# First unit's splits ahead of the masks, its value steps ahead of its scores, late constants on POOL in six pieces

## What was changed

The first unit's splits run ahead of the scaling and parting of the masks, which move into the loop (slot 15 of iteration -2). Unit 1 is rounded five slots later. The second value step of unit 0 moves from between the scores (slot 4 of iteration -1) to slot 12 of iteration -2. One stack fill goes from the SP queue to the ACT queue. The late constants are prepared by POOL in six pieces in iteration 2 instead of by DVE in one at the end of iteration 1, with waits of their own.

```diff
--- before.py
+++ after.py
@@ -34,9 +34,11 @@
 
 
 LOADS_AT = (-1, 0, 1, 2)
-LATE_AT = 1
-SECOND_ROUND = 5 - 3 * CHUNKS
+LATE_AT = 2
+LATE_STEPS = {CHUNKS * LATE_AT + slot: n for n, slot in enumerate((0, 1, 3, 4, 7, 8))}
+SECOND_ROUND = 10 - 3 * CHUNKS
 FIRST_FILL_AT = 11 - 2 * CHUNKS
+MASKS_AT = 15 - 2 * CHUNKS
 BIAS_AT, BIAS_BEFORE = CHUNKS * 4 + 9, 4 * 4 + 1
 MHA1_WEIGHTS = (2, 3, 4)
 
@@ -72,7 +74,7 @@
         round=14 - 3 * CHUNKS,
         first_score=[1, 1, 3, 3, 4, 5, 6, 6, 7, 8, 9, 11, 12, 14, 15, 16],
         first_work=[((11,), 'values', 2, 0),
-                    ((4,), 'values', 1, 1),
+                    ((12,), 'values', 2, 1),
                     ((3,), 'max', 0, 1),
                     ((5,), 'turn_y', -1, 2),
                     ((7,), 'project', 2, 0),
@@ -502,7 +504,9 @@
     SCALED, IDENT_R, PARTED = 2, 3, 5
     c["masks_scaled"], c["masks_parted"] = SCALED, PARTED
     l0_rows_in, late_in, late_done, bvwo = sem("l0_rows_in"), sem("late_in"), sem("late_done"), sem("bv_times_wo")
-    wo_in = sem("wo_in")
+    wo_in, bias_rows = sem("wo_in"), sem("bias_rows")
+    PAD_SCALED, PAD_REST, PAD_PARTED, BV_WIDE, MASKS1_SCALED, LATE_DONE = 2, 4, 6, 10, 12, 14
+    c["late_done_at"], c["masks1_scaled"] = LATE_DONE, MASKS1_SCALED
     late_loads = [(mask1[:, :], io["mask1"][0, 0]), (mask1t[:, :], io["mask1_t"]), (pad[0:NB, :], io["mask2"][:, 0, 0, :])]
     late_loads += [(t[:, :], io[n].partition_broadcast(P)) for n, t in rows.items()]
     late_loads += [(t[:, :], io[f"{m}_{n}"]) for n, ts in (("bq", bq), ("bk", bk), ("bv", bv)) for m, t in ts.items()]
@@ -543,7 +547,7 @@
 
     def store_pad(sp):
 
-        sp.wait_ge(late_done, 10)
+        sp.wait_ge(late_done, PAD_PARTED)
         sp.dma_start(io["mask2_parts"].rearrange("t b m -> b t m"), pad_parts[0:NB, :, :]).then_inc(c["mask2_stored"], 16)
 
     def make_ident(pool):
@@ -579,6 +583,9 @@
         dve.wait_ge(masks_in, 16 * 2)
         for t in (mask0, mask0t):
             nc.vector.tensor_scalar(t[:], t[:], MASKED, None, ALU.mult).then_inc(masks_ready, 1)
+
+    def part_masks(dve):
+
         nc.vector.tensor_copy(ident_r[:, :], ident[:, :]).then_inc(masks_ready, 1)
         dve.wait_ge(masks_ready, SCALED)
         nc.vector.tensor_copy(mask0t_parts[:, 0, :, :], mask0t[:, :, :]).then_inc(masks_ready, 1)
@@ -586,30 +593,36 @@
         nc.vector.tensor_tensor(mask0t_parts[:, 1, :, :], mask0t[:, :, :], mask0t_parts[:, 0, :, :], ALU.subtract
                                 ).then_inc(masks_ready, 1)
 
-    def prepare_late(dve):
-
-        dve.wait_ge(late_in, 16 * len(late_loads))
-        nc.vector.tensor_scalar(pad[:], pad[:], MASKED, None, ALU.mult).then_inc(late_done, 1)
-        nc.vector.memset(bvw[:], 1.0).then_inc(late_done, 1)
-        for t in (mask1, mask1t):
-            nc.vector.tensor_scalar(t[:], t[:], MASKED, None, ALU.mult)
-        for m in bq:
-            nc.vector.tensor_scalar(bq[m][:, :], bq[m][:, :], float(D) ** -0.5, None, ALU.mult)
-        dve.wait_ge(late_done, 2)
-        nc.vector.tensor_copy(pad_parts[:, 0, :], upper(pad[:, :])).then_inc(late_done, 1)
-        nc.vector.tensor_tensor(pad_rest[:, :], pad[:, :], upper(pad[:, :]), ALU.subtract).then_inc(late_done, 1)
-        for i, m in enumerate(("mha1", "mha2")):
-            for kt in range(2):
-                nc.vector.tensor_scalar(bvw[:, 2 * i + kt, :], bvw[:, 2 * i + kt, :], bv[m][:, kt:kt + 1],
-                                        None, ALU.mult).then_inc(late_done, 1)
-        dve.wait_ge(late_done, 4)
-        nc.vector.tensor_copy(pad_parts[:, 1, :], upper(pad_rest[:, :])).then_inc(late_done, 1)
-        nc.vector.tensor_tensor(pad_parts[:, 2, :], pad_rest[:, :], upper(pad_rest[:, :]), ALU.subtract
-                                ).then_inc(late_done, 1)
+    def prepare_late(pool, n):
+
+        if n == 0:
+            pool.wait_ge(late_in, 16 * len(late_loads))
+            nc.gpsimd.tensor_scalar(pad[:], pad[:], MASKED, None, ALU.mult).then_inc(late_done, 1)
+            nc.gpsimd.memset(bvw[:], 1.0).then_inc(late_done, 1)
+        elif n == 1:
+            pool.wait_ge(late_done, PAD_SCALED)
+            nc.gpsimd.tensor_copy(pad_parts[:, 0, :], upper(pad[:, :])).then_inc(late_done, 1)
+            nc.gpsimd.tensor_tensor(pad_rest[:, :], pad[:, :], upper(pad[:, :]), ALU.subtract).then_inc(late_done, 1)
+        elif n == 2:
+            pool.wait_ge(late_done, PAD_REST)
+            nc.gpsimd.tensor_copy(pad_parts[:, 1, :], upper(pad_rest[:, :])).then_inc(late_done, 1)
+            nc.gpsimd.tensor_tensor(pad_parts[:, 2, :], pad_rest[:, :], upper(pad_rest[:, :]), ALU.subtract
+                                    ).then_inc(late_done, 1)
+        elif n == 3:
+            for i, m in enumerate(("mha1", "mha2")):
+                for kt in range(2):
+                    nc.gpsimd.tensor_scalar(bvw[:, 2 * i + kt, :], bvw[:, 2 * i + kt, :], bv[m][:, kt:kt + 1],
+                                            None, ALU.mult).then_inc(late_done, 1)
+        elif n == 4:
+            for t in (mask1, mask1t):
+                nc.gpsimd.tensor_scalar(t[:], t[:], MASKED, None, ALU.mult).then_inc(late_done, 1)
+        else:
+            for m in bq:
+                nc.gpsimd.tensor_scalar(bq[m][:, :], bq[m][:, :], float(D) ** -0.5, None, ALU.mult).then_inc(late_done, 1)
 
     def turn_bias(pe, bank):
 
-        pe.wait_ge(late_done, 8)
+        pe.wait_ge(late_done, BV_WIDE)
         pe.wait_ge(wo_in, 16 * 2)
         for i, wo in enumerate((mha1_wo, mha2_wo_early)):
             for kt in range(2):
@@ -619,17 +632,18 @@
 
     def add_bias(dve, bank):
 
+        dve.wait_ge(late_in, 16 * len(late_loads))
         nc.vector.tensor_tensor(rows["ln2_b"][:, :], rows["ln2_b"][:, :], rows["ffn_b2"][:, :], ALU.add)
         nc.vector.tensor_tensor(rows["ln1_b"][:, :], rows["ln1_b"][:, :], rows["mha2_bo"][:, :], ALU.add
-                                ).then_inc(late_done, 1)
+                                ).then_inc(bias_rows, 1)
         dve.wait_ge(bvwo, 1)
-        dve.wait_ge(late_done, 11)
+        dve.wait_ge(bias_rows, 1)
         for i, n in enumerate(("mha1_bo", "ln1_b")):
             ins = nc.vector.tensor_tensor(rows[n][:, :], rows[n][:, :], bank[:, i * L:(i + 1) * L], ALU.add)
         ins.then_inc(c["bias_added"], 1)
 
     c["setup"] = dict(load_taps=load_taps, store_pad=store_pad, make_ident=make_ident, expand_taps=expand_taps,
-                      prepare_masks=prepare_masks, prepare_late=prepare_late, turn_bias=turn_bias, add_bias=add_bias)
+                      prepare_masks=prepare_masks, part_masks=part_masks, prepare_late=prepare_late, turn_bias=turn_bias, add_bias=add_bias)
     c["loads"] = list(zip((-2, *LOADS_AT), (load_masks, load_l0_rows, load_late(0), load_late(1), load_weights)))
     c["load_mha2_weights"] = load_mha2_weights
     c["l0_rows_loads"] = len(l0_rows)
@@ -889,8 +903,7 @@
                 fill_slot(sp, u, 5, (0,))
                 sp.wait_ge(first_hi, 2)
                 fill_slot(sp, u, 0, (0, 1))
-                for s in (3, 5):
-                    fill_slot(sp, u, s, (1,))
+                fill_slot(sp, u, 3, (1,))
                 sp.wait_ge(split_done, 2)
                 fill_slot(sp, u, 2, (1,))
 
@@ -1283,6 +1296,8 @@
                         act.wait_ge(stack_in[u.par][half], filled(units[u.u - 2], half))
                 args = {"scale": p.SCALE if side == 0 else 1.0}
                 if not p.conv:
+                    if u.u == mha1.first and i == 0:
+                        act.wait_ge(c["late_done"], c["late_done_at"])
                     args["bias"] = ((c["bq"], c["bk"])[side])[("", "mha1", "mha2")[p.index]][:, g:g + 1]
                 if u.u == 0:
                     nc.scalar.activation(parts[:, u.par, i, HI, :], bank[:, :], ACT.Identity, **args).then_inc(first_hi, 1)
@@ -1294,6 +1309,8 @@
 
             def fill_first_rest(u):
 
+                act.wait_ge(first_hi, 2)
+                fill_slot(act, u, 5, (1,))
                 act.wait_ge(mid_done, 2)
                 fill_slot(act, u, 1, (1,))
                 fill_slot(act, u, 4, (0, 1))
@@ -1515,6 +1532,8 @@
                 j, h0 = p.SCO[i]
                 if u.u == 0 and i == 0 and piece == 0:
                     dve.wait_ge(c["masks_ready"], c["masks_scaled"])
+                if u.u == mha1.first and i == 0 and piece == 0:
+                    dve.wait_ge(c["late_done"], c["masks1_scaled"])
                 if piece == 0:
                     if i % 8 == 0 and u.u:
                         dve.wait_ge(work_mm, banks.count(units[u.u - 1], "max", i // 8))
@@ -1646,10 +1665,12 @@
             rest_of_first_c()
             weight_low(0, 1)
             c["setup"]["expand_taps"](dve, "v")
-            c["setup"]["prepare_masks"](dve)
             for t in iterations:
                 for slot in range(CHUNKS):
                     now = CHUNKS * t + slot
+                    if now == MASKS_AT:
```

(6 more changed lines are left out.)

## What the kernel has to compute

```python
def layer0(q, k, mask, wq, wk, wv, gamma, beta):      # H = 8 heads, q = x, k = v = ctx, [B, 128, 256]
    qh, kh, vh = (grouped_conv3(t, w) for t, w in ((q, wq), (k, wk), (k, wv)))   # reflect padding
    scores = einsum('bhdl,bhdm->bhlm', qh, kh) / sqrt(8) - 1e9 * mask
    o = einsum('bhlm,bhdm->blhd', softmax(scores), vh)
    return swapaxes(layernorm(o + swapaxes(q, 1, 2)) * gamma + beta, 1, 2)

def layer1(x, enc, look_ahead_mask, padding_mask, ...):   # 16 heads of 16, width 256, DFF 1024
    out1 = layernorm(x + mha(x, x, x, look_ahead_mask, mha1...)) * ln1_g + ln1_b
    out2 = layernorm(out1 + mha(enc, enc, out1, padding_mask, mha2...)) * ln2_g + ln2_b
    return layernorm(out2 + relu(out2 @ ffn_w1 + ffn_b1) @ ffn_w2 + ffn_b2) * ln3_g + ln3_b
# mha: logits = qh @ kh.T / sqrt(16) + mask * -1e9; softmax; @ vh; @ wo + bo
```

## Baseline

| what | value |
|---|---|
| median (3 runs) | 614.28 us |
| profiled execution, its own time | 614.68 us |
| span of its slowest core (all cores 605.0 to 612.9) | 612.9 us |
| PE, DVE, ACT, POOL busy | 87%, 77%, 65%, 57% |
| 20 to 25 us: PE busy, granted clock | 1.02 us, 0.79 |
| 25 to 40 us: PE busy, granted clock | 10.10 us, 0.50 |
| 80 to 100 us: PE, DVE, POOL busy, granted clock | 15.43, 18.00, 13.53 us, 0.86 |

### One profiled run, no edit

The page is one execution under the profiler, slowest core; times in us unless marked ns, Lnnn a source line. Parts: engine busy times, 40 slices in busy tenths (PEclk is TensorE's granted clock), DMA queues, the critical chain, the costliest instruction groups (busy, mean ns, idle before and its releaser), DMA issues.

```text
span 612.9 us, 16415 instructions; the slowest of 8 cores (605.0 to 612.9 us)
## 1 busy us (share of the span) xinstructions
PE 535.4 (87%) x5812; PEld 435.3 (71%) x5812; DVE 472.4 (77%) x1789; ACT 398.5 (65%) x794; POOL 350.3 (57%) x557
## 2 busy tenths in 40 slices
PE   7579997898999889898888789798999779999996
PEld 6346766676687667676767668587777558898896
DVE  6468998898989776879889898857677665665666
ACT  4227674877677777677786757777776588745530
POOL 3224683868677685767678858657574263431212
PEclk9759997999999999899998979999999999999999
DMA  5374454644344355667939474677968944043021
GB/s 127 86 166 83 121 147 108 184 130 120 92 110 129 104 155 143 162 155 195 200 108 217 138 180 119 162 190 190 190 138 162 213 152 104 1 138 103 1 70 68
DMA packets 140009, 82.14 MB, mean 134 GB/s; under 512 B 10088, under 2 KB 139672, under 8 KB 139928
## 3 DMA queue, kind: packets, MB, share of 16 engines
q1 hardware_dynamic: 137832, 80.04, 52.3%
q10 hardware_dynamic: 2096, 1.06, 0.7%
HBM read 27.69 MB, written 14.69 MB: 69 GB/s over the span
## 4 chain that ended last, share of the span: by engine, by line
PE 47%; DVE 19%; POOL 10%; ACT 9%; issue 7%; DMA 6%; SPq 1%; ACTq 0%; POOLq 0%; DVEq 0%
PE bank L1203 7%; PE bank L1220 7%; DVE junk L1536 6%; PE bank L1147 6%; PE bank L1052 4%; DVE bank L1548 4%; PE bank L1094 4%; PE bank L1129 4%; DMA q_stack<-max_rows 4%; ACT probs L1329 3%; PE bank L1049 3%; POOL yproj L1724 2%; PE bank L1069 2%; DVE max_parts L1527 2%; PE bank L1075 2%
## 5 line engine op out<-in xcount | busy, mean ns | idle before, releaser
L1329 ACT ACTIVATE probs<-bank 128x512 f32<-128x512 f32 x256 | 151.9, 599 | 79.8 <-DVE bank L1548 59.2
L1536 DVE CUSTOM_DVE_ANT_0 junk<-bank,mask 128x256 bf16<-128x256 f32 (+1 forms) x512 | 153.9, 350 | 24.1 <-PE bank L1094 22.4
L1760 POOL TENSOR_TENSOR rstd<-moments,minus_half 128x1 f32<-128x1 f32 x80 | 47.6, 595 | 81.7 <-DVE moments L1632 78.0
L1548 DVE TENSOR_TENSOR bank<-bank,mask0t 128x512 f32<-128x512 f32 x104 | 71.9, 692 | 10.4 <-PE bank L1129 9.8
L1147 PE MATMUL bank<-probs,vals 128*17 128x128 f32 x2048 | 70.2, 279 | 4.1 <-ACT probs L1329 3.9
L1724 POOL TENSOR_TENSOR yproj<-yproj,parts 128x512 f32<-128x512 f32 x46 | 53.4, 1160 | 26.3 <-ACT parts L1292 25.3
L1147 PEld LDWEIGHTS bank<-probs,vals 128*17 128x17 f32 x2048 | 51.8, 99 | 11.6 <-issue 5.7
L1728 POOL TENSOR_TENSOR parts<-yproj,parts 128x512 bf16<-128x512 f32 x46 | 53.4, 1162 | 11.0 <-ACT parts L1390 7.7
L1094 PE MATMUL bank<-q_stack 96*128 96x256 bf16 x256 | 48.3, 294 | 11.9 <-DVE max_parts L1536 6.3
L1129 PE MATMUL bank<-q_stack 99*128 99x128 bf16 x512 | 50.9, 223 | 7.7 <-ACT probs L1329 6.3
L1129 PE MATMUL bank<-q_stack,k_stack 99*128 99x128 bf16 (+1 forms) x512 | 51.1, 224 | 5.4 <-DMA q_stack<-max_rows 4.5
(11 more groups left out here) (176 smaller groups left out, 1424.7 us busy)
## 6 DMA issues: line engine op xcount, KB each, us to landing
q_stack<-parts SPq DMA_DIRECT2D x135, 128.0 KB
k_stack<-parts SPq DMA_DIRECT2D x96, 128.0 KB
q_stack<-parts SPq DMA_DIRECT2D x96, 64.0 KB
rows_o<-resid SPq DMA_DIRECT2D x8, 512.0 KB, 4.2
cols_o<-y_t SPq DMA_DIRECT2D x16, 256.0 KB, 3.9
xin<-cols_o SPq DMA_DIRECT2D x16, 256.0 KB, 4.2
resid<-rows_o SPq DMA_DIRECT2D x8, 512.0 KB, 4.7
x_pad<-in_x SPq DMA_DIRECT2D x8, 256.0 KB, 3.6
```

What stands on the lines that cost most here:

```text
L1329: nc.scalar.activation(probs[:, i % RING, :], tbank[i % 2][:, :], ACT.Exp).then_inc(att_exp, 1)
L1536: ins = nc.vector.tensor_tensor_reduce(out=junk[:, i % 2, cols], in0=sbank[i % 2][:, cols], in1=mask, scale=1.0, scalar=LOWEST, op0=ALU.ad ...
L1548: nc.vector.tensor_tensor(bank, bank, mask.unsqueeze(1).to_broadcast([P, 4, P]), ALU.add).then_inc(att_masked, 1)
L1760: nc.gpsimd.tensor_tensor(r, var, c["minus_half"][:, :], ALU.pow).then_inc(rstd_done, 1)
```

## Expected

The prediction took VectorE to hold everything up in two stretches, the start and the late constants. Gains of 3 + 2 + 5.2 - 1 = 9.2 us from 614.3 gave 605.1, taken as 605.5 us, range 601.5 to 609.5.

## Timing with the edit

The edit saved 1.3% of the run time.

The changed kernel takes 607.47 us (median of 4 runs, 606.95 to 608.80) against 615.52 us before on the same chip: a ratio of 0.9871, 95% interval 0.9841 to 0.9901. It is 8.0 us faster. The prediction was 605.5 us, in a range of 601.5 to 609.5. The kernel before was timed again beside the experiments, on the same chip: its median was then 614.67 us over 15 runs, and against that the change brings 7.2 us. Runs in a second, slower state of the chip (one of the kernel with the new start alone, 651.73 us, one of that with the pieces spread, 626.26 us, and one of 16 of the kernel before, 645.56 us) are left out of all times and ratios.

A forecast was written before the change was run, and what follows sets the result against it.

The forecast's parts named there:

- The first score: Start-up, TensorE: expected near 21.0 us instead of 23.98, 3 us gained, held back by unit 1's projections.
- The last split: Start-up, VectorE, unit 0: expected to end at about 14.2 us instead of 18.64, 4.4 us earlier, with splits before masks.
- the masks: Start-up, VectorE: 4.1 us of work moved after the splits, expected to end near 18.5 us, still in time.
- Unit 1's projections: TensorE, ahead of the scores: expected to end at about 21.0 us instead of 18.53, as unit 1's rounding moves later.
- The value step: Unit 0's second value step leaves the chain between the scores, where it took 2.56 us at half clock; counted as 2 us.
- The late constants on VectorE: VectorE from 88.80 to 94.03 us, between two chain steps: 5.2 us that nothing hides, expected to leave VectorE whole.
- what POOL gives back: POOL takes the constants in the next unit: about 5 us of work, mostly in idle time, 1 us given back.
- late normalisations: The way in which POOL's added work in the next unit was expected to give back 1 us.
- The gain was forecast to last to the end: Later units run at a steady pace after one another, so the 9.2 us shift should last to the end.

## Afterwards

### Why the prediction was right

**Main cause.** VectorE stood in the way at two places that hardly touch one another, and the change clears both. At the start, with unit 0's splits ahead of the masks and its second value step ahead of its scores, the first transpose of the row maxima comes at 29.8 us instead of 34.9 (medians of the cores), and VectorE's first reciprocal of unit 1, the mark used below, 5.2 us earlier. With only the start changed the kernel took 610.08 us (0.9931 of before) and led by 5.2 us at the marks of units 2 to 4. Later, the constants on VectorE made one stage, from unit 1's mark to unit 2's, 29.0 us long, and it is 25.3 with them on POOL, while the next stage becomes 1.65 us longer. With only the late constants moved to POOL the kernel took 611.72 us (0.9957) and led by 2.2 us. Together they lead by 7.3 us at unit 3, and the kernel measures 607.47 us against 615.52 (against 614.67, the median of 15 later runs of the kernel before, it is 7.2 us).

**The first score was forecast 3 us earlier; it comes 2.1 us earlier.** Its start went from 23.80 to 21.73 us, median of the cores. The reason given held: what binds is no longer the stack but unit 1's projections, which the later rounding holds back. The last split was forecast to end at 14.2 and ended at 15.26 on the slowest core, as VectorE took 1.73 us for it instead of 0.69, beside a subtraction on POOL; the masks ended at 18.2 (the forecast's own 14.2 + 4.1 makes 18.3, not 18.5). Neither shows in the first score, which follows straight on the projections. Unit 1's projections were forecast to end near 21.0. They do so, within 0.2 us, on three of the four cores whose clock stayed full (20.8, 21.0 and 21.2 us; 21.7 on the fourth). On the other four TensorE was granted 0.66 to 0.71 from 15 to 20 us, and the projections ended at 22.0 to 23.0. That is most of the missing 0.9 us: on the four cores at the full clock the first score starts at 20.9 in the median, 2.9 us earlier than before. The forecast left the clock out there: waiting for the later rounding, TensorE idles for 2.56 us ahead of these projections on every core, where it idled for 0.3 to 0.6 and kept 0.97 to 1.00 before.

**The value step was counted at 2 us; it is worth 2 to 3.** From the first score to the first transpose of the maxima the changed kernel takes 8.1 us instead of 11.1, 3.0 less. With the value step alone put back between the scores the kernel took 609.49 us (0.9917 of before, against 0.9871), and was 2.7 us behind at unit 1. The chain does hold the step (the stretch to the transpose was then 9.7 us instead of 8.1), but the clock has a share: between 20 and 25 us TensorE is now granted 0.95 to 1.00 instead of 0.50 to 0.86, so the first scores also run faster, four of them in 0.61 us instead of 1.04. The sum for the start is right partly by luck, as its two errors cancel: 3 + 2 = 5 forecast, 2.1 + 3.0 at the transpose and 5.2 at unit 1 measured.

**The late constants on VectorE were said to be on the path whole, 5.2 us.** Nearly right: the stage that held them took 28.99 us (median of the cores) and takes 24.20 without a stretch by them or by POOL's pieces, which makes 4.8. But the 5.2 us were not all work: 2.2 of them are two short instructions that took 1.3 us each, both beside a subtraction on POOL, where their like took 0.15 and 0.21.

**The step that was mis-sized is what POOL gives back: 1 us was forecast, 2.7 measured.** The two stages with POOL's pieces take 25.27 and 26.20 us, where 24.20 and 24.55 are to be had: 1.1 + 1.65. The pieces were taken for 5 us, mostly in POOL's idle time; they are 6.3, of which 2.4 in the four scalings of the wide bias alone, and they stand in slots where POOL has other things to hand on: the split of the maxima, the residual, the rest of the next projection. ScalarE waited 4.0 us for that rest between 70 and 120 us. The forecast named late normalisations; the chain shows the maxima and the projection's rest beside them. With the same pieces spread over two iterations, in slots behind a step for which POOL waits for VectorE, ScalarE waited 1.8 us for it, the stages lost 0.8 us in all, and the kernel took 604.04 us, 0.9834 of before against 0.9871: 3.4 us less by the medians, 2.3 by the ratios, 1.7 by the mark of unit 4. So the cost is shown to lie in how the pieces are put on POOL. That it is their place rather than their amount rests on comparing stages: one with 19.65 us of POOL's work was stretched by 1.1 us, another with 21.29 not at all. Whether all of them could be hidden in one iteration was not tried.

**The gain was forecast to last to the end.** It does: 7.3 us ahead at unit 4, 6.9 at unit 15, 8.0 by the times (7.2 against the 15 later runs). On the way the lead wanders between 6.9 and 8.2, and the cause of that is open. Sum forecast: 3 + 2 + 5.2 - 1 = 9.2 us; measured at the marks: 5.2 + 4.8 - 2.7 = 7.3, and 8.0 by the times.

### What to carry to other kernels

A block of set-up work on an engine that is busy for 90% of a steady stage can cost nearly its whole length, once (4.8 of 5.2 us here); look for a stage that is longer than its neighbours (29.0 us against 24.6 here). An engine that has enough idle time in sum (5.9 us a stage) can take the work, but ask of each piece what the engine does next: ahead of a step that others wait for it costs time, ahead of one for which the engine waits itself it need not. The same six pieces cost 2.7 us in one arrangement and 0.8 us in another. In a start-up, ask after each shortening what stands next in TensorE's order, and whether the engine idles ahead of it: after 2.56 us of that it ran at a lower clock on half of the cores here.

### What the runs showed of the hardware

The granted clock fell after the same gap on some cores and not on others. After the same instructions, with 2.56 us of idle time ahead of unit 1's projections on every core, 4 of 8 cores of the changed kernel ran them at a granted clock of 1.00 and 4 at 0.66 to 0.71 (15 to 20 us); with the value step put back (4.00 us of idle time on every core) all 8 were between 0.51 and 0.76. It is not settled by the gap alone: two other kernels have the very same start-up and the same 2.56 us, and of their cores 7 of 8 fell to 0.66 to 0.77 (pieces spread) and 4 of 8 to 0.66 to 0.82 (the start alone changed). The full level is 2.4 GHz and 0.50 in these columns is 1.2 GHz. Nine of these matmuls took 2.34 us at the full clock and 3.71 on a core that lost it.

VectorE and POOL held one another up. VectorE's last split of unit 0 (both inputs in SBUF) took 1.73 us where it otherwise takes 0.69: it started at 13.53, 0.09 us behind a POOL subtraction of 1.27 us, and ended at 15.26, 0.55 us after that one was over at 14.71. POOL's next subtraction, from 14.67, took 1.72 us where its like later took 1.28. The Trainium skill, page "SBUF — State Buffer", section "Who interferes with whom", says that a VectorE instruction with two SBUF inputs contends with a GpSimd instruction that reads SBUF. By that rule the trace agrees: 1.73 against 0.69, and the same on all 8 cores. It did not delay the first score here, which waited for the projections. In the kernel before, late constants on VectorE ran long beside POOL as well:

```profile
89.90 1.28 POOL L1702 TENSOR_TENSOR x_parts<-x_pad,x_parts 128x516 fp32r<-128x516 f32 x1
89.95 1.33 DVE L597 TENSOR_SCALAR mha_bq_s<-mha_bq_s 128x2 f32<-128x2 f32 x2
91.14 1.28 POOL L1702 TENSOR_TENSOR c_parts<-c_pad,c_parts 128x516 fp32r<-128x516 f32 x1
91.19 1.32 DVE L599 COPY pad_parts<-pad_rows 128x128 bf16<-128x128 bf16 x1
...
93.69 0.21 DVE L606 COPY pad_parts<-pad_rest 128x128 bf16<-128x128 bf16 x1
```

The first of the two tiny scalings took 1.26 us and the second 0.15 (as core 0 shows them apart), and the copy 1.32 where the same copy a little later took 0.21. Each began 0.05 us behind a subtraction on POOL. So some 2.2 of VectorE's 5.2 us were spent beside POOL's work, and the constants themselves were about 3.0, an estimate from these rows; on POOL they took 6.3.

POOL's scalings, which have one input tile, took longer than its two-input operations. A scaling of 128x128 took 0.53 us with a constant and 0.60 with a scalar per partition, a two-input operation of the same shape 0.45, and VectorE 0.22 for the scaling with a constant. From start to start, which is the safer reading on POOL, it is 0.49, 0.58 and 0.41. A plain copy of that shape to bf16 took 0.29, against 0.21 on VectorE, and the two-input subtraction into bf16 0.40 against 0.28. The Trainium skill, page "GPSIMD Engine Reference", section "4.1 Engine selection", has two-input operations about twice as slow as on VectorE and one-input ones "roughly line-rate". For the scalings at 128 elements the measurement says otherwise, and it decides.
